# Flamingo-style stack of four attentions and four mixtures on one core: seams between stages reordered

**Trace summary.** One profiled execution on the slowest core, in us unless ns is written; L12 is line 12 of the kernel. 1 busy time (PEld: TensorE's weight loads), 2 busy tenths in 40 slices (PEclk: granted clock), 3 DMA queues, 4 the chain that ended last, 5 costly groups with the idle time before them and its releaser, 6 DMA issues.

```text
span 484.1 us, 14470 instructions
## 1 busy us (share of the span) xinstructions
PE 452.3 (93%) x5945; PEld 339.5 (70%) x5960; DVE 325.9 (67%) x754; ACT 229.3 (47%) x531; POOL 164.4 (34%) x263
## 2 busy tenths in 40 slices
PE   8899889999998899999868999999999898999996
PEld 3567656884676456777636787878777556889885
DVE  5887556764675799888836855545543568688785
ACT  1425653313357341667775424444443447556651
POOL 4446521253373321888640212112220320121191
PEclk9999999999999999999999999999999999999999
DMA  8990006331000000000000211222112202124211
GB/s 280 339 189 6 25 1 202 122 126 44 3 5 3 1 1 1 4 5 3 24 24 0 70 42 51 61 66 62 52 47 68 66 2 80 34 76 152 98 57 55
DMA packets 29474, 30.82 MB, mean 64 GB/s; under 512 B 2256, under 2 KB 25312, under 8 KB 29408
## 3 DMA queue, kind: packets, MB, share of 16 engines
q1 hardware_dynamic: 28240, 28.22, 19.6%
q10 hardware_dynamic: 1168, 1.66, 1.2%
HBM read 29.29 MB, written 0.59 MB: 62 GB/s over the span
## 4 chain that ended last, share of the span: by engine, by line
PE 78%; DVE 6%; issue 6%; ACT 4%; POOL 4%; DMA 0%; ACTq 0%; POOLq 0%; DVEq 0%
PE psum L624 75%; POOL rstd_slot L1747 1%; PE psum L768 1%; PE psum L1101 1%; DVE x_norm L1903 1%; POOL shift_slot L1749 1%; POOL x_tok L1732 1%; DVE hid L2023 1%; POOL w_up_lo L1759 1%; ACT act_out L1467 1%; PE psum L638 1%; PE psum L848 0%; ACT act_out L1447 0%; POOL var_slot L1744 0%; DVE x_tok L2104 0%
## 5 line engine op out<-in xcount | busy, mean ns | idle before, releaser
L1759 POOL TENSOR_TENSOR w_up_lo<-w_up,w_up_hi 128x512 fp32r<-128x512 f32 (+1 forms) x32 | 38.6, 1207 | 202.0 <-ACT w_up_hi L1421 130.2
L624 PEld LDWEIGHTS psum<-w_dn,hid 128*32 128x32 f32 (+1 forms) x1344 | 79.4, 137 | 11.3 <-issue 6.1
L624 PE MATMUL psum<-w_dn,hid 128*32 128x128 f32 (+1 forms) x1344 | 84.6, 275 | 2.0 <-DVE hid L2045 0.7
L624 PE MATMUL psum<-xT_hi,w_up_lo 128*128 128x512 f32 x136 | 59.4, 437 | 4.4 <-DVE hid L2023 2.9
L1915 DVE TENSOR_REDUCE raw_max<-psum 128x8 f32<-128x512 f32 x64 | 41.2, 686 | 21.2 <-PE psum L624 21.1
L624 PE MATMUL psum<-xT_lo,w_up_hi 128*128 128x512 f32 x136 | 53.5, 393 | 0.0
L624 PE MATMUL psum<-xT_hi,w_up_hi 128*128 128x512 f32 x136 | 53.4, 392 | 0.0
L1398 ACT ACTIVATE probsT<-psum 128x1024 f32<-128x1024 f32 x32 | 32.8, 1024 | 42.3 <-PE psum L624 42.3
L2175 DVE TENSOR_TENSOR hid<-act_out,psum 128x512 f32<-128x512 f32 x28 | 19.2, 687 | 37.2 <-ACT act_out L1569 37.1
L1689 POOL TENSOR_TENSOR k_blk<-kT,const 128x512 f32<-128x512 f32 x24 | 25.3, 1057 | 47.6 <-PE psum L624 39.6
L624 PE MATMUL psum<-zero_bf 128*128 128x512 bf16 x137 | 37.1, 406 | 2.0 <-POOL zero_bf L1655 0.9
(11 more groups left out here) (238 smaller groups left out, 941.4 us busy)
## 6 DMA issues: line engine op xcount, KB each, us to landing
comb_row<-combine SPq DMA_DIRECT2D x17, 512.0 KB, 4.0
v_blk<-in_value_zeros SPq DMA_DIRECT2D x2, 2048.0 KB, 18.1
w_up<-in_L_ffn_w SPq DMA_DIRECT2D x32, 128.0 KB, 2.3
w_dn<-in_L_ffn_w SPq DMA_DIRECT2D x16, 128.0 KB, 2.1
w_up<-in_L_ffn_mlp_w SPq DMA_DIRECT2D x8, 256.0 KB, 2.6
hid<-in_ctx SPq DMA_DIRECT2D x2, 512.0 KB, 16.0
w_up<-in_L_ffn_gate_up_proj SPq DMA_DIRECT2D x8, 128.0 KB, 2.4
w_dn<-in_L_ffn_mlp_w SPq DMA_DIRECT2D x8, 128.0 KB, 2.1
```

Of the source, the lines that this page charges most:

```text
L624: return nc.tensor.matmul(o, l, r, start=start, stop=stop)
L1759: pool.tensor_tensor(w_up_lo[:, slot, 0:m], w_up[:, slot, 0:m], w_up_hi[:, slot, 0:m].bitcast(F32), ALU.subtract).then_inc(w_lo_ready[f], 1)
```

**Timings so far.**

- median of three runs: 487.26 us (486.11 to 487.61)
- the profiled execution, its time: 485.9 us
- its span in the profile: 484.1 us
- TensorE, matmuls: 452.3 us busy, 93%
- VectorE: 325.9 us busy, 67%
- ScalarE: 229.3 us busy, 47%
- GpSimd: 164.4 us busy, 34%
- chain that ended last: TensorE 78%, VectorE 6%, issue 6%, ScalarE 4%, GpSimd 4%
- granted TensorE clock: 1.0 (2.4 GHz) in all stretches

**Computes.**

```
x: [16, 64, 128] float32; ctx_1024 is the context, _layernorm has no weights
x = x + jnp.tanh(g_xattn[0]) * _L0_xattn_ref(_layernorm(x), ctx_1024, ...)   # 16 heads, rope, mask
x = x + jnp.tanh(g_ffn[0])   * _L0_ffn_ref(_layernorm(x), ...)               # 8 experts, top 2, silu(gate) * up
x = x + jnp.tanh(g_xattn[1]) * _L1_xattn_ref(_layernorm(x), ctx_1024, ...)
x = x + jnp.tanh(g_ffn[1])   * _L1_ffn_ref(_layernorm(x), ...)               # self attention + 8 linear experts
x = x + jnp.tanh(g_xattn[2]) * _L2_xattn_ref(_layernorm(x), ctx_1024, ...)
x = x + jnp.tanh(g_ffn[2])   * _L2_ffn_ref(_layernorm(x), ...)               # 16 experts, each picks its tokens:

    router_logits = jax.nn.silu(hidden_states @ router_w1) @ router_w2
    expert_probs = jax.nn.softmax(router_logits.transpose(0, 2, 1), axis=-1)   # over the tokens
    expert_weights, token_indices = jax.lax.top_k(expert_probs, cap)
    expert_weights = expert_weights / (expert_weights.sum(-1, keepdims=True) + 1e-09)
    gate = jax.nn.silu(jnp.einsum('becd,edf->becf', expert_inputs, w1))
    value = jnp.einsum('becd,edf->becf', expert_inputs, w2)
    expert_out = jnp.einsum('becf,efd->becd', gate * value, w3)                # scattered back, weighted

x = x + jnp.tanh(g_xattn[3]) * _L3_xattn_ref(_layernorm(x), ctx_1024)        # softmax(x ctx^T / sqrt(128)) ctx
x = x + jnp.tanh(g_ffn[3])   * _L3_ffn_ref(_layernorm(x), ...)               # RMS norm, 8 experts, top 2, swiglu
```

**Patch.** Four seams are touched. (1) In the last two experts of the first mixture half 0 of both experts comes first, then half 1 of both; the second expert's weights are split one step earlier, and the half-0 sum waits for all but two downs. The queries of half 0 are projected before the transposes of half 1, and these transposes wait only for their own half; matmuls of zeros ahead of them go from 20 to 15. (2) At the choice router both SiLUs of its hidden layer come after the last transposed tile, the logits are computed after one early up instead of two, and VectorE does the split of half 1 and the first two products inside the router's softmax. (3) The scatter of picked rows waits for each half of the rows by itself. (4) Ahead of the transposes of the fourth attention's probabilities the matmuls of zeros go from 9 and 6 to 1 and 2.

```
--- before.py
+++ after.py
@@ -177,7 +177,7 @@
 
 
 
-    first = e == 0 and f != 1
+    first = e == 0 and f != 1 or f == 0 and e == FFN_DENSE[0] // 2 - 1
     return [(k, c) for k in ((0, 2, 1, 3) if first else range(4)) for c in range(FFN_C[f])]
 
 
@@ -629,9 +629,9 @@
                     keep_warm((5, 0)[half], 2)
                     pe.wait_ge(out_added, 3 + half)
                 else:
-                    keep_warm(((20, 0), (17, 7))[n == 7][half], 2 if n == 7 else 0)
+                    keep_warm(((15, 0), (17, 7))[n == 7][half], 2 if n == 7 else 0)
                     if n == 2:
-                        pe.wait_ge(out_added, 2)
+                        pe.wait_ge(out_added, half + 1)
                     pe.wait_ge(xn_ready, NT * (n - (n == 7)) + 4 * half + 4)
                 for i in range(4):
                     dst = bank[(4 if n == 6 else 6) + half][:, i * P:(i + 1) * P]
@@ -944,10 +944,10 @@
                     last = mm(o[:, :], hi, xT_lo[:, ts], start=False)
                 last.then_inc(up_psum, 1)
 
-            def early_ups(f, state):
-
-                for j, (k, c) in enumerate(pair_order(f, 0)[:EARLY_UPS[f]]):
-                    up(f, state, 0, j, k, c)
+            def early_ups(f, state, which):
+
+                for j in which:
+                    up(f, state, 0, j, *pair_order(f, 0)[j])
 
             def tile_sums(f, t, p2=None):
 
@@ -1104,9 +1104,10 @@
             def scatter(pair):
 
 
-                pe.wait_ge(rows_copied, 2 * pair + 2)
                 pe.wait_ge(pickT_ready, pair + 1)
                 for k in range(4):
+                    if k % 2 == 0:
+                        pe.wait_ge(rows_copied, 2 * pair + 1 + k // 2)
                     for r in range(2):
                         for p2 in range(2):
                             rows, toks = slice(S * r, S * (r + 1)), slice(S * p2, S * (p2 + 1))
@@ -1155,7 +1156,6 @@
             def normed_and_projected(n, weights):
                 for half in range(2):
                     transposes_of_x(n, x_norm, half)
-                for half in range(2):
                     pe.wait_ge(xT_ready, NT * n + 4 * half + 4)
                     for w in weights:
                         project(w, xT, half)
@@ -1226,13 +1226,13 @@
             pe.wait_ge(e1_added, 8 * (NT - 1))
             mha(2, 3, while_draining=last_drain)
             router_hidden(1)
-            early_ups(1, states[1])
-
+            early_ups(1, states[1], range(1))
             for half in range(2):
                 pe.wait_ge(r1_ready, half + 1)
                 for t in range(4 * half, 4 * half + 4):
                     last = mm(bank[6][:, 256 + t * 16:256 + (t + 1) * 16], r1[:, t * P:(t + 1) * P], rw2[:, :])
             last.then_inc(r2_psum, 1)
+            early_ups(1, states[1], range(1, 2))
 
             pe.wait_ge(r2_ready, 1)
             nc.tensor.transpose(bank[7][:, 0:P], r2[:, :, :], ident).then_inc(r2T_psum, 1)
@@ -1264,7 +1264,7 @@
                         if i == 3:
                             last.then_inc(s3_psum, 1)
             for g in range(2):
-                keep_warm(9 - 3 * g, 3 - g)
+                keep_warm(1 + g, 3 - g)
                 pe.wait_ge(p3_ready, g + 1)
                 for k in range(2):
                     last = nc.tensor.transpose(bank[2 + g][:, k * P:(k + 1) * P], p3[:, 4 * g + 2 * k:4 * g + 2 * k + 2, :], ident)
@@ -1432,8 +1432,6 @@
                         split_up(f, 0, k + 3)
                     if k == 0:
                         split_x(f, 0)
-                    if k == 3 and f == 1:
-                        router_hidden(0)
                 return hook
 
             def router_hidden(half):
@@ -1456,6 +1454,8 @@
                         local = 4 * chunks * e + j
                         n = pair0 + local
                         u, ej, slot = j % 2, j % per, k // 2
+                        if f == 0 and last and j == 0:
+                            split_up(f, e, 1)
                         if f < 2:
                             if not first or j >= done:
                                 silu(f, state, e, j)
@@ -1473,7 +1473,7 @@
                             between(j)
                             if j == 3 * chunks - (f != 1):
                                 split_up(f, 1, 0)
-                        elif ej == SPLIT_UP_AT[f] and not (last and slot):
+                        elif ej == SPLIT_UP_AT[f] and not (last and (slot or f == 0)):
                             split_up(f, e + slot, 1 - slot)
 
                 run_experts(act, f, body)
@@ -1546,9 +1546,10 @@
                 self_values(g)
             combT_halves(1, (6, 3))
             mha(2, 3, while_draining=early_splits(1))
+            router_hidden(0)
+            router_hidden(1)
+            silu(1, states[1], 0, 0)
             split_x(1, 1)
-            silu(1, states[1], 0, 0)
-            router_hidden(1)
             silu(1, states[1], 0, 1)
             router_2()
 
@@ -2097,7 +2098,7 @@
                         xs = x_tok[:, :, :].rearrange("p (k r) d -> p r k d", r=2)[:, :, 2 * half:2 * half + 2, :]
                         src = psum[:, 6:8, 256 * half:256 * (half + 1)].rearrange("p r (k d) -> p r k d", k=2)
                     else:
-                        dve.wait_ge(down_psum, pair0 + per * FFN_E[f] - chunks * (1 - half))
+                        dve.wait_ge(down_psum, pair0 + per * FFN_E[f] - (2 if f == 0 else 1) * chunks * (1 - half))
                         src = bank[6 + half][:, :].rearrange("p (t d) -> p t d", t=4)
                     if f == 2:
                         dve.wait_ge(x_grown, NT)
@@ -2271,6 +2272,7 @@
                 dve.wait_ge(r2_psum, 1)
                 v.tensor_copy(r2[:, :, :], bank[6][:, 256:256 + NT * 16].rearrange("p (t e) -> p e t", t=NT))\
                     .then_inc(r2_ready, 1)
+                product(1, states[1], 0, 0)
                 dve.wait_ge(r2T_psum, 1)
                 src = bank[7][:, 0:P].rearrange("p (f s) -> p f s", f=2)
 
@@ -2278,6 +2280,8 @@
                     return ap.unsqueeze(2).broadcast_to([P, 2, S])
                 link(v.reduce_max(rcol[:, :], src, AX))
                 v.tensor_tensor(rwork[:, :, :], src, over_tokens(rcol[:, :]), ALU.subtract).then_inc(dve_to_act, 1)
+                split_x(1, 1)
+                product(1, states[1], 0, 1)
                 dve.wait_ge(act_to_dve, 4)
                 link(v.reduce_sum(rcol[:, :], rp[:, :, :], AX))
                 link(v.reciprocal(rcol[:, :], rcol[:, :]))
@@ -2301,9 +2305,6 @@
                 link(v.reciprocal(rcol[:, :], rcol[:, :]))
                 link(v.tensor_scalar(rcol[:, :], rcol[:, :], gates[:, 6:7], None, ALU.mult))
                 v.tensor_tensor(rsel[:, :, :], rp[:, :, :], over_tokens(rcol[:, :]), ALU.mult).then_inc(rsel_ready, 1)
-            split_x(1, 1)
-            for j in range(2):
-                product(1, states[1], 0, j)
             choice_router(lambda j: product(1, states[1], 0, 2 + j))
             ffn(1, states[1], 5)
 
```

**Outcome.** The edit saved 0.51% of the run time.

The changed kernel takes 485.58 us (median of 20 runs, 483.64 to 487.23) against 487.95 us before (20 runs, 485.94 to 492.55). The ratio is 0.9949, 95% interval 0.9929 to 0.9969: 0.5% faster, 2.4 us. The two profiled executions do not show it: the one after took 486.53 us, the one before 485.9 us, because the one after has a stretch at half the TensorE clock and the one before has none.

What follows compares the result with a forecast made beforehand. TensorE was taken to hold three quarters of the chain of waits, so only seams could change: 0.8 - 0.35 - 0.55 - 0.65 = -0.75 us, from 487.26 to 486.5 us, between 484.9 and 488.1.

Steps and rivals of the forecast that it cites:

- slower outcome: Whole kernel: about 488.3 us if the early projection costs 0.8 to 1.0 us and shorter dummies and reordered router return nothing.
- the queries ahead of half 1's transposes: End of the first mixture: ready transposes slip behind a 1.0 us projection, delaying the first scores; cost about 0.8 us.
- the new expert order: End of the first mixture: half 0 needs the second expert's weight load, so it completes at the same time; nothing won.
- the router: Choice router: logits come about 2.5 us earlier, but queueing lets only about 0.35 us reach the third up.
- the split scatter wait: Scatter of picked rows: nothing inside the loop; at the last pair the 0.78 us wait shrinks by 0.55 us.
- the fewer zeros: Fourth attention, before the probability transposes: 0.65 us gained, not 1.7, because VectorE is in the other half's scores until 388.42.

**Why the prediction was right in direction and too small.**

The main cause of the 2.4 us: with the new order at the choice router (the router of the mixture whose experts pick their tokens) TensorE no longer falls to half clock at that seam. It used to wait 1.67 us for the last transposed tile, behind a table load and a SiLU on ScalarE; now it waits 0.35 us. In part of the runs the experts' first matmuls behind that wait ran at 1.2 GHz: of four profiled executions with the old router three fell there, of four with the new router none. With the router put back alone in the changed kernel the time was 488.59 us, against 485.58 us with it (ratios to the kernel before 1.0024 and 0.9949, with intervals that do not touch), and the runs at a mean clock of 0.993 and below came back (8 of 12, against 1 of 20). Over all kernels that ran, those with the new router had 6 of 50 runs at 0.993 or below and none at 0.990 or below; those with the old router and no zeros in the wait had 48 of 105 and 25 of 105.

In means, the kernel before takes 488.05 us over all runs and 485.85 us at full clock, the changed kernel 485.62 us and 484.99 us: of 2.43 us, 0.86 us is work and 1.57 us is clock. How much of the clock's part the router brings by itself is known only roughly. Put alone on the kernel before, it gave 486.55 us (ratio 0.9975, 0.9948 to 1.0003), and the clock's part there, the mean over all runs less the mean at full clock, was 1.53 us, against 2.20 us before and 0.63 us in the changed kernel.

The forecast was 486.5 us, between 484.9 and 488.1, from 487.26 us: 0.75 us faster. The change measured 2.37 us between medians, three times that, and 0.5% faster, where the forecast gave its largest chance, 0.55, to less than 0.3% either way and 0.28 to faster than that. That 485.58 us lies inside the range is in part luck: the seams explain about 1 us of it, and the rest comes from the clock, for which the forecast had no term. Its slower outcome, 488.3 us, lay outside its own range.

Point by point, by the steps measured between the same events at full clock:

- The prediction said that the queries ahead of half 1's transposes cost 0.8 us, since these were ready first. They cost 0.95 us (10.64 us to 11.59 us from the half-0 sum to the next attention's first scores), and with the queries alone put back the kernel took 483.39 us. The mechanism was right, the term a little small, since all of the projection arrives: it started at 115.96 us, and by the spacing of before (6.91 us from the sum at 109.02 us) the transposes would have started at 115.93 us; they started at 116.92 us.
- It said that the new expert order (half 0 of the last two experts ahead of half 1) wins nothing, because half 0 then waits for the second expert's weights. The trace bears out the wait: 1.69 us of idle ahead of the last four downs, against 0.18 us ahead of the last two before. Whether a few tenths are won or lost is open; with the whole end of the first mixture put back as before, the queries' order with it, the time was 485.62 us, equal to the changed kernel's.
- It gave the router 0.35 us. It gains 0.69 us. The prediction stopped at the third up (the third block of the experts' first matmuls), which came 0.29 us earlier, and there it was right. It failed to follow the exponential, which came 0.67 us earlier (10.02 us after the drain's last root instead of 10.69 us), and with it the third SiLU and product, which free the fifth up.
- It gave the split scatter wait 0.55 us; it measured 0.44 us. It gave the fewer zeros 0.65 us, held to that by VectorE being in the other half's scores; they measured 0.80 us. VectorE's order was indeed the bound, not the 1.9 us of zeros: it leaves those scores 7.76 us after the mixture's sum in both traces and now takes the reciprocal at once.
- Their sum is -0.98 us where the prediction had -0.75 us. The runs at full clock agree: 485.85 us to 484.99 us.
- What the prediction lacked is a term for the clock. The profile before showed 1.00 in every stretch of one execution, and that was taken for the kernel's clock. That execution took 485.9 us, below all three times then at hand (486.11 to 487.61 us), and these lay 1.5 us apart, twice the change that was forecast; later runs of the same kernel reached 493.11 us. The page "TensorE: Matmul & The Clock Gate" of the Trainium skill, section "What's actually happening", says that the window of the activity monitor runs freely and does not start anew with the kernel. The runs are consistent with that, for one and the same program had mean clocks from 0.982 to 1.000, but none of them tests it.
- The split scatter wait and the fewer zeros, put alone on the kernel before, shortened their steps by 1.24 us in the trace and the time by nothing (488.27 us, ratio 0.9998, 0.9965 to 1.0031), with no run of 12 at full clock. Whether the zeros taken away cost clock elsewhere stays open.

Filling the old wait with seven matmuls of zeros and reordering nothing took 487.45 us against 488.46 us (ratio 0.9971, 0.9941 to 1.0001), with five of 12 runs at 0.993 or below. It points the same way but proves nothing: whether the shorter wait alone keeps the clock, or the router's different spread of work after it as well, is not shown.

**What to carry to other kernels.**

One profiled execution shows one draw of the clock: where the times spread by more than a few tenths of a per cent, list the mean clock of every run, compare runs at equal clock for what the order gives, and count the low-clock runs for the rest. A short wait of TensorE behind a thin stretch is worth more than its length, because what follows it may run at half clock. A fall in one trace, or none, proves little; count them over the profiled executions that there are. And work put ahead "while waiting" helps only if the thing waited for comes later than that work ends: here the transposes would have been ready as that work began, and 0.95 us were lost.

**What the runs showed of the hardware that I had not expected.**

- Behind a wait of 1.67 us, with TensorE only partly busy in the microseconds ahead of it, the clock fell to 0.50 in three of four profiled executions. In the fourth the same wait had no such effect, though the stretch from 252 to 254 us held 0.33 us of work there and 0.30 us in one that fell: the amount of work does not tell the two apart.
- The order at the router removes only that fall. In the nine profiled executions the clock also fell near 19 us (two), near 242 us (four) and near 420 us (four); in two of the three with a fall at the router a second came right behind it, near 265 us.
- One more stretch at half clock costs 1.1 to 1.7 us here (485.85, 487.32, 489.00 and 490.07 us at mean clocks of 1.000, 0.996, 0.993 and 0.990; the profiled executions at 0.996 have one such stretch, those at 0.993 have two).
- The table loads took 1.28 us and the next activation, where it waited for nothing else, began 0.01 to 0.05 us later (261.57 to 262.85, then 262.87). The page "ScalarE: Activation LUTs" of the Trainium skill, section "What ACT_TABLE_LOAD costs", gives about 1.28 us for the load and another 1.38 us of drain; the load agrees, the drain shows in no trace here: the activation before the load ends 0.01 to 0.03 us ahead of it.
